# Clip, squares and first base of an RK4 step in halves, and an earlier place for r_new

### What does this kernel compute?

```python
def derivative(q, p, drive):
    dq = q - q ** 3 / 3.0 - p + drive + jnp.tanh(q) @ coupling.T + bias
    dp = EPSILON * (q + ALPHA - BETA * p)
    return dq, dp

def step(q, p, drive):            # RK4, DT = 0.01, four derivatives
    ...
    q = jnp.clip(q + DT / 6.0 * (dq1 + 2 * dq2 + 2 * dq3 + dq4), -20, 20)
    p = jnp.clip(p + DT / 6.0 * (dp1 + 2 * dp2 + 2 * dp3 + dp4), -20, 20)
    return (q, p), q

out = x + swapaxes(scan(step, (cond, cond), swapaxes(x, 0, 1)), 0, 1)
```

### What was edited?

Stage 0 clips the state in two halves, each with its own semaphore. ScalarE squares the clipped state in halves into a new tile `sq_first`. The scaled base `base0_up` is gone: its factor goes into the constants of the cubic (`FIRST_CUBE`, `FIRST_EDGE`), and `prepare` adds to `e0` itself. `r_new` goes ahead of the splits of stage 3, with a wait for `q_ready[1]`, and the cubic of stage 3 is in halves too. ScalarE's wait for `rn_ready` goes. One of four stores to `y_nat` moves from stage 3 to stage 2 of another step, and two waits change places in GpSimd twice.

```diff
@@ -11,7 +11,6 @@
 AX = mybir.AxisListType
 
 DT, EPSILON, ALPHA, BETA, CLAMP = 0.01, 0.08, 0.7, 0.8, 20.0
-TOP_SQUARE = CLAMP * CLAMP
 LO = 2048.0
 H = 0.5 * DT
 
@@ -57,8 +56,15 @@
 THIRD = 11184811 / 2.0 ** 25
 Q2_SHARE = fp32_near((2.0 + R3[3]) / 3.0, 0)[0]
 LAST_SHARE = (1.0 + R3[2]) / 3.0 + (2.0 + R3[3]) / 3.0 - Q2_SHARE + (1.0 + H) / 3.0 - THIRD + (R3[1] - 1.0) / 3.0 + THIRD
-LAST_CUBE, LAST_EDGE = min(((-c, e) for c in fp32_near(H / 9.0, 8) for e in fp32_near(LAST_SHARE / c, 1)),
-                           key=lambda ce: abs(-ce[0] * ce[1] - LAST_SHARE))
+
+def cube_and_edge(near, share):
+
+    return min(((-c, e) for c in fp32_near(near, 8) for e in fp32_near(share / c, 1)), key=lambda ce: abs(-ce[0] * ce[1] - share))
+
+
+LAST_CUBE, LAST_EDGE = cube_and_edge(H / 9.0, LAST_SHARE)
+
+FIRST_CUBE, FIRST_EDGE = cube_and_edge(H / 3.0, 1.0 + H)
 G_TIMES = [1.0, 1.0, 2.0, 1.0 / 3.0]
 
 
@@ -118,10 +124,11 @@
         q_init = sb("q_init", [P, J, B])[:, :, :]
         t_hilo = [sb(f"t_hilo{i}", [P, J, 2, B], fp16) for i in range(2)]
         t_lo_top = sb("t_lo_top", [P, 2])
+        sq_first = sb("sq_first", [P, J, B])[:, :, :]
         pre = sb("pre", [P, J, B])[:, :, :]
         r0 = sb("r0", [P, J, B])[:, :, :]
         r_new = sb("r_new", [P, J, B])[:, :, :]
-        names = ("m_r", "e_r", "y_r", "m_q", "y_q", "e0", "e2", "base0", "base0_up", "lz", "base1", "b2", "base2", "e3", "eq",
+        names = ("m_r", "e_r", "y_r", "m_q", "y_q", "e0", "e2", "base0", "lz", "base1", "b2", "base2", "e3", "eq",
                  "yi", "rz", "rv", "q1_m", "q1_v", "q1_c", "q2_v", "q2_x", "ru", "z", "base3")
         t = {name: sb(name, [P, J, B])[:, :, :] for name in names}
 
@@ -161,16 +168,19 @@
 
         rough_ready, q_ready, th_ready, tf_ready = sems("rough_ready"), sems("q_ready"), sems("th_ready"), sems("tf_ready")
         tl_ready, a_ready, closable = sems("tl_ready"), sems("a_ready"), sems("closable")
-        sq_ready = sem("sq_ready")
-        q_clipped, r_clipped = sem("q_clipped"), sem("r_clipped")
+        sq_ready = sems("sq_ready")
+        q_clipped, r_clipped = sems("q_clipped"), sem("r_clipped")
         m_r_ready, e_r_ready, y_r_ready = sem("m_r_ready"), sem("e_r_ready"), sem("y_r_ready")
         m_q_ready, y_q_ready, eq_ready = sem("m_q_ready"), sem("y_q_ready"), sem("eq_ready")
-        z_ready, base0_up_ready = sem("z_ready"), sem("base0_up_ready")
+        z_ready = sem("z_ready")
         q1_m_ready, q1_v_ready, q1_c_ready = sem("q1_m_ready"), sem("q1_v_ready"), sem("q1_c_ready")
         e0_ready, e2_ready, lz_ready, b2_ready, e3_ready = (sem(f"{n}_ready") for n in ("e0", "e2", "lz", "b2", "e3"))
         base_ready = [sem(f"base{k}_ready") for k in range(K)]
         yi_ready, rz_ready, rv_ready, rn_ready = sem("yi_ready"), sem("rz_ready"), sem("rv_ready"), sem("rn_ready")
         ru_ready, q2_v_ready, q2_x_ready = sem("ru_ready"), sem("q2_v_ready"), sem("q2_x_ready")
+
+        def square_of(k, h):
+            return half(sq_first if k == 0 else sq_ps, h)
 
         def half(ap, h):
             return ap[:, h * HJ:(h + 1) * HJ, :]
@@ -244,7 +254,7 @@
 
             def turn_y(c, j):
                 if j == 0:
-                    pe.wait_ge(q_clipped, CH * (c + 1) + 1)
+                    pe.wait_ge(q_clipped[1], CH * (c + 1) + 1)
                     pe.wait_ge(hd_ready, J * min(c + 2, NCH))
                     if c == NCH - 1:
                         pe.wait_ge(y_ready, J * c)
@@ -358,18 +368,20 @@
                     act.activation(half(tf_ps, h), half(q_at, h), ACT.Tanh,
                                    scale=one_over_s).then_inc(tf_ready[h], 1)
 
+            def squares_of_first(step):
+                for h in range(2):
+                    act.wait_ge(q_clipped[h], step + 1)
+                    act.activation(square_of(0, h), half(q0_of(step), h), ACT.Square, scale=one_over_s).then_inc(sq_ready[h], 1)
+
             def square():
-                act.activation(sq_ps, q_at, ACT.Square, scale=one_over_s).then_inc(sq_ready, 1)
+                act.activation(sq_ps, q_at, ACT.Square, scale=one_over_s).then_inc(sq_ready[1], 1)
 
             act.wait_ge(weights_taken, J)
             for step in range(T):
                 c, s = divmod(step, CH)
                 n = K * step
                 tanhs(n, 0)
-                if step > 0:
-                    act.wait_ge(rn_ready, step)
-                square()
-                act.wait_ge(q_clipped, step + 1)
+                squares_of_first(step)
                 scaled(t["m_q"], q0_of(step), -LAM * MU).then_inc(m_q_ready, 1)
                 act.wait_ge(r_clipped, step + 1)
                 scaled(t["m_r"], r0, -LAM).then_inc(m_r_ready, 1)
@@ -422,8 +434,8 @@
                 if s == 0:
                     pool.wait_ge(hd_ready, J * (c + 1))
                 add(t["e0"], hd_of(step), r0, e0_ready)
+                pool.wait_ge(q_clipped[1], m)
                 pool.wait_ge(e0_ready, m)
-                pool.wait_ge(q_clipped, m)
                 add(t["base0"], q0_of(step), t["e0"], base_ready[0])
                 pool.wait_ge(m_q_ready, m)
                 pool.wait_ge(m_r_ready, m)
@@ -453,8 +465,8 @@
                     pool.wait_ge(q1_v_ready, m)
                     pool.wait_ge(rz_ready, m)
                     add(t["ru"], t["rz"], t["q1_v"], ru_ready)
+                    pool.wait_ge(ru_ready, m)
                     pool.wait_ge(q2_v_ready, m)
-                    pool.wait_ge(ru_ready, m)
                     add(t["rv"], t["ru"], t["q2_v"], rv_ready)
                 pool.wait_ge(q2_x_ready, m)
                 pool.wait_ge(z_ready, m)
@@ -495,8 +507,8 @@
             link(dve.tensor_scalar(q_least, q_least, q_top[:, 0:1], None, ALU.subtract))
             link(dve.tensor_scalar(p_less, cond_ps, -1.0, P0, ALU.mult, ALU.add))
             dve.tensor_scalar(r0, p_less, scales[:, 1:2], None, ALU.mult).then_inc(r_clipped, 1)
-            dve.tensor_scalar(q_init, cond_ps, s_up[:, 0:1], None, ALU.mult).then_inc(q_clipped, 1)
             for h in range(2):
+                dve.tensor_scalar(half(q_init, h), half(cond_ps, h), s_up[:, 0:1], None, ALU.mult).then_inc(q_clipped[h], 1)
                 dve.tensor_scalar(half(rough, h), half(cond_ps, h), s_up[:, 0:1], None,
                                   ALU.mult).then_inc(rough_ready[h], 1)
                 dve.tensor_scalar(half(q_at, h), half(cond_ps, h), s_up[:, 0:1], None,
@@ -508,48 +520,34 @@
                 dve.scalar_tensor_tensor(w_lo[:, k, :], w_hi[:, k, :], -LO, w_up[k % 2][:, :], ALU.mult,
                                          ALU.add).then_inc(weights_taken, 1)
 
-            HALVED = (0, 1, 2)
-
             def clip_q(step):
-                dve.wait_ge(q_ready[1], K * step + 1)
-                dve.scalar_tensor_tensor(q0_of(step), q_at, q_top[:, 0:1], q_least, ALU.min,
-                                         ALU.max).then_inc(q_clipped, 1)
+                for h in range(2):
+                    dve.wait_ge(q_ready[h], K * step + 1)
+                    dve.scalar_tensor_tensor(half(q0_of(step), h), half(q_at, h), q_top[:, 0:1], half(q_least, h), ALU.min,
+                                             ALU.max).then_inc(q_clipped[h], 1)
 
             def split_tanh(n, h):
                 dve.wait_ge(tf_ready[h], n + 1)
                 dve.tensor_tensor_reduce(t_lo(n, h), half(tf_ps, h), t_hi(n, h), LO, 0.0, ALU.subtract, ALU.max,
                                          t_lo_top[:, h:h + 1]).then_inc(tl_ready[h], 1)
 
-            def first_base(step):
-                dve.wait_ge(e0_ready, step + 1)
-                dve.wait_ge(q_clipped, step + 1)
-                dve.scalar_tensor_tensor(t["base0_up"], q0_of(step), 1.0 + H, t["e0"], ALU.mult,
-                                         ALU.add).then_inc(base0_up_ready, 1)
-
-            def cubic(n, k, step, h, of):
-                if h == 0 or k not in HALVED:
-                    dve.wait_ge(sq_ready, n + 1)
+            def cubic(n, k, step, h):
                 if k == 0:
-                    if h == 0:
-                        dve.wait_ge(q_clipped, step + 1)
-                    ins = dve.scalar_tensor_tensor(of(a_ps), of(sq_ps), TOP_SQUARE if step else 3.0e38, of(q0_of(step)),
-                                                   ALU.min, ALU.mult)
-                else:
-                    ins = dve.scalar_tensor_tensor(of(a_ps), of(sq_ps), -LAST_EDGE if k == K - 1 else -3.0, of(q_at),
-                                                   ALU.add, ALU.mult)
-                ins.then_inc(a_ready[h], 1)
+                    dve.wait_ge(sq_ready[h], step + 1 if h == 0 else n + 1)
+                elif h == 0:
+                    dve.wait_ge(sq_ready[1], n + 1)
+                edge = (FIRST_EDGE, 3.0, 3.0, LAST_EDGE)[k]
+                dve.scalar_tensor_tensor(half(a_ps, h), square_of(k, h), -edge, half(q_at if k else q0_of(step), h), ALU.add,
```

(32 more changed lines are left out.)

### What did one profiled run look like?

One profiled execution on the slowest core, in us unless ns is written; L12 is line 12 of the kernel. 1 busy time (PEld: TensorE's weight loads), 2 busy tenths in 40 slices (PEclk: granted clock), 3 DMA queues, 4 the chain that ended last, 5 costly groups with the idle time before them and its releaser, 6 DMA issues.

```text
span 1540.5 us, 103478 instructions
## 1 busy us (share of the span) xinstructions
PE 1274.7 (83%) x37141; PEld 1135.3 (74%) x37141; DVE 1387.6 (90%) x12953; ACT 1194.4 (78%) x8073; POOL 1166.2 (76%) x3842
## 2 busy tenths in 40 slices
PE   5888888888888888888888888888888888888886
PEld 4777777777777777777777777777777777777776
DVE  6999999899999999999999989999889999999997
ACT  5778777777777777777787878777777777777776
POOL 3777777777777777777777777777777777777775
DMA  1000000000000000000000000000000000000000
GB/s 51 5 18 18 18 18 4 18 18 18 18 6 17 18 18 18 18 4 18 18 18 18 5 17 18 18 18 16 7 18 18 18 18 4 18 18 18 11 6 16
DMA packets 9788, 24.47 MB, mean 16 GB/s; under 512 B 548, under 2 KB 552, under 8 KB 9272
## 3 DMA queue, kind: packets, MB, share of 16 engines
q1 hardware_dynamic: 9272, 17.86, 4.5%
HBM read 9.47 MB, written 8.39 MB: 12 GB/s over the span
## 4 chain that ended last, share of the span: by engine, by line
DVE 65%; ACT 24%; issue 10%; PE 1%; DMA 0%; DVEq 0%; ACTq 0%; POOL 0%
ACT t_hilo L355 15%; DVE pre L552 15%; DVE t_hilo L520 14%; DVE rough L560 10%; DVE tf_ps L538 6%; DVE q_at L569 5%; ACT tf_ps L358 5%; DVE q_all L515 4%; DVE r_new L556 4%; DVE tf_ps L535 2%; DVE y_nat L578 2%; DVE base_up L526 1%; ACT hd L343 1%; DVE t_lo_top L520 1%; ACT q_v L350 1%
## 5 line engine op out<-in xcount | busy, mean ns | idle before, releaser
L262 PE MATMUL g_even_low_odd<-t_hilo,w_hi 128*128 128x16 f16 (+1 forms) x12288 | 801.8, 180 | 243.4 <-ACT t_hilo L355 239.9
L262 PEld LDWEIGHTS g_even_low_odd<-t_hilo,w_hi 128*128 128x128 f16 x12288 | 565.6, 105 | 380.1 <-ACT t_hilo L355 377.3
L262 PE MATMUL g_even_low_odd<-t_hilo,w_lo 128*128 128x16 f16 x8192 | 671.3, 174 | 1.6 <-issue 1.6
L355 ACT ACTIVATE t_hilo<-rough 128x32 f16<-128x32 f32 x2048 | 356.5, 221 | 322.4 <-DVE rough L560 280.2
L262 PE MATMUL g_ps<-t_hilo,w_lo 128*128 128x16 f16 x8192 | 478.8, 174 | 1.4 <-issue 1.3
L262 PEld LDWEIGHTS g_even_low_odd<-t_hilo,w_lo 128*128 128x128 f16 x8192 | 456.5, 104 | 1.1 <-issue 1.1
L520 DVE CUSTOM_DVE_ANT_1 t_hilo<-tf_ps,t_hilo 128x32 f16<-128x32 f32 x2048 | 312.3, 189 | 117.7 <-ACT tf_ps L358 117.5
L262 PE MATMUL g_ps<-t_hilo,w_hi 128*128 128x32 f16 x8192 | 411.2, 191 | 0.4
L262 PEld LDWEIGHTS g_ps<-t_hilo,w_lo 128*128 128x128 f16 x8192 | 377.0, 104 | 2.4 <-issue 2.1
L262 PEld LDWEIGHTS g_ps<-t_hilo,w_hi 128*128 128x128 f16 x8192 | 308.6, 107 | 1.4 <-DVE t_lo_top L520 0.7
L358 ACT ACTIVATE tf_ps<-q_at 128x32 f32<-128x32 f32 x2048 | 306.5, 180 | 1.6 <-DVE q_at L569 1.2
(11 more groups left out here) (77 smaller groups left out, 2269.8 us busy)
## 6 DMA issues: line engine op xcount, KB each, us to landing
x_nat<-in_x SPq DMA_DIRECT2D x32, 256.0 KB
out<-y_nat SPq DMA_DIRECT2D x32, 256.0 KB
c_nat<-in_L_cond_coupling SPq DMA_DIRECT2D x1, 1024.0 KB, 5.6
cond_nat<-in_cond SPq DMA_DIRECT2D x1, 32.0 KB, 5.4
bias_nat<-in_L_cond_bias SPq DMA_DIRECT2D x1, 2.0 KB
```

Source lines behind the costliest of these rows:

```text
L262: return pe.matmul(out, w[:, k, j * P:(j + 1) * P], rhs, start=first, stop=False, skip_group_check=True)
L355: act.activation(t_hi(n, h), half(rough, h), ACT.Tanh, scale=one_over_s).then_inc(th_ready[h], 1)
```

### How fast was the old version?

| what | value |
|---|---|
| time, median of 3 (lowest, highest) | 1543.12 us (1543.11, 1543.35) |
| profiled execution: time, span | 1542.67 us, 1540.5 us |
| granted TensorE clock | 1.0 of full speed |
| VectorE busy | 1387.6 us (90%) |
| TensorE busy | 1274.7 us (83%) |
| ScalarE busy | 1194.4 us (78%) |
| GpSimd busy | 1166.2 us (76%) |
| VectorE idle ahead of the split of the tanh (L520) | 117.7 us, ended by ScalarE's tf_ps |
| start of a full-state ScalarE copy to the start of the next | 0.15 us |

### Faster or slower?

Slower: a run takes 1.1% more time than it did.

| | before | after |
|---|---|---|
| time, median (lowest, highest) | 1543.11 us (1542.68, 1543.35), 4 runs | 1560.52 us (1559.80, 1561.12), 4 runs |
| ratio, 95% interval | | 1.0113 (1.0095 to 1.013) |
| profiled execution: time, span | 1542.67 us, 1540.5 us | 1559.8 us, 1557.7 us |
| VectorE / TensorE / ScalarE / GpSimd busy | 90 / 83 / 78 / 76% | 92 / 84 / 78 / 74% |

The change costs 17.4 us, 0.068 us a step. The timeline of the kernel after, all engines, over stage 3 and the next stage 0 of one step without work on x or y, has the lines that answer to the earlier trace rows. The columns are the same; `x2` on a line is two instructions in one row.

The account below looks back on a forecast made before the run. One loop of VectorE and ScalarE was taken to bound the kernel, about 5.85 us a step. Seven steps in eight gain 0.11 us, one loses 0.04: 0.09 a step, times 255 is 23 us, so 1520 us, range 1507 to 1535.

Parts of the forecast that it names:

- r_new fits in VectorE's idle 0.17 us ahead of the split and delays it by 0.03 us: Stage 3: rv ends at 716.13, r_new starts at about 716.16 and holds the split from 716.27 to about 716.30.
- Moving r_new away and halving the cubic saves 0.06 us behind the split: Stage 3: r_new's 0.14 us leaves the place after the cubic, half cubics cost 0.08 us more; stage gain 0.02 us.
- The half clips cost no time, base_up is gone, and stage 0 could close 0.15 us earlier: Stage 0: first clip fits beside the last small close, base_up's 0.14 us of issue goes; VectorE closes some 0.15 us earlier.
- The cubics of stage 0 keep their length: Stage 0: the forecast counted no change in the cubics' length, only base_up's 0.14 us of issue ahead of them.
- ScalarE leaves 0.08 us of slack in stage 0 and then limits it; the gain is 0.09 us: Stage 0: two half squares at 0.12 us replace one of 0.15, slack falls from 0.17 to 0.08 us; gain about 0.09.
- e0 has more time, so no wait arises there: GpSimd's e0: the earlier r_new leaves it more time, so no wait arises; no size given.
- The step in eight with x loses 0.06 us in stage 0: Stage 0, one step in eight: ScalarE also takes x and has no slack; stage about 0.06 us longer, step loses 0.04.
- The strongest way to the other side: rv 0.2 us after r_new's new place, splits wait, half squares fill ScalarE; loses 0.05 us a step, 1556 us; slower 0.06.

Follow-up runs that it names:

- stage 3's part alone: The kernel before with only r_new ahead of the splits and stage 3's cubic in halves; 1562.21 us, ratio 1.0139.

### Why was the prediction wrong?

The forecast was 1520 us, faster by 23; the kernel after takes 1560.5 us, slower by 17.4. The main cause of the loss lies in stage 3. r_new, at its early place ahead of the splits of the tanh, is not done there before GpSimd has finished two sums: rv, which r_new reads, and base3, which runs beside it. The splits, next in VectorE's order, start 0.619 us after the stage's first rounded tanh in place of 0.468. That delay of 0.15 us is as long as the issue time that r_new frees at its old place (0.14 us), so the move pays for nothing, and what the half cubics cost (about 0.07 us) is left as loss: stage 3 lasts 1.540 us in place of 1.455. These two edits alone, made in the kernel before, cost 21.2 us. Stage 0, which was to gain 0.09 us, brought nothing: 1.585 us, before 1.586.

No run had r_new early and the cubic of stage 3 whole, so how the two edits share the loss follows only from this sum. With r_new put back and the half cubics kept, stage 3 still took 1.523 us.

Point by point:

- *r_new fits in VectorE's idle 0.17 us ahead of the split and delays it by 0.03 us.* This is the step that failed for the main cause. The split was delayed by 0.151 us. r_new starts 0.10 us after rv's end (0.436 against 0.335), not 0.03, and takes 0.254 us in place of 0.216, with the split 0.18 us behind its start, not 0.14. When r_new read an earlier sum and waited for no late data, it started at 0.329, took 0.351 us and ended 0.07 us behind base3; the split came at 0.604 and the kernel took 1552.95 us. So r_new's data in time would not have been enough: VectorE was idle in the gap, but GpSimd was busy. At its old place r_new had GpSimd idle beside it. Where both sums end earlier, the step holds: in the one step in eight with x, rv ends at 0.200 us and base3 at 0.476, the split starts at 0.481 where it was 0.450 before, 0.03 us late as forecast, and stage 3 lasts 1.402 us in place of 1.433.
- *Moving r_new away and halving the cubic saves 0.06 us behind the split.* Right in size: from the split to the first close it is 0.701 us in place of 0.756. With the half cubics and r_new at its old place it was 0.825, so the halves cost 0.07 us.
- *The half clips cost no time, base_up is gone, and stage 0 could close 0.15 us earlier.* Wrong, in small part by the clips. From the start of one half clip to the next instruction it is 0.165 us, twice, where the whole clip took 0.215; the first starts 0.10 us earlier, yet the splits start at 0.559 us, before 0.542. A clip reads its upper bound per partition, and halving pays for that twice. With the upper bound as an immediate, which leaves the upper clip out, the half clips took 190 ns in place of 249, stage 0 fell to 1.468 us and the kernel took 1538.2 us, the only variant faster than the kernel before (ratio 0.9982).
- *The cubics of stage 0 keep their length.* Implied without a reason, and wrong; this is what used up the 0.15 us. Without base_up the first cubic starts about 0.14 us earlier (0.778 in place of 0.913), but the second only 0.003 (1.011 in place of 1.014). Before, a cubic read its square from PSUM and took 0.187 us beside GpSimd's base0. Now it reads sq_first and the clipped state, both from SBUF, and takes 0.316 us, ending 0.057 us after base0. With base0 put behind it, it took 0.198 us and stage 0 fell to 1.546 us; that kernel took 1576.4 us, since GpSimd's later sums then held r_new longer.
- *ScalarE leaves 0.08 us of slack in stage 0 and then limits it; the gain is 0.09 us.* The slack allows 0.08 us at most, not 0.09. Its list got longer by more than forecast: y_r starts at 1.395 us in place of 1.252 (0.14, not 0.09), as the second half square waits for the second half clip. In the kernel after it isn't what limits stage 0; VectorE's close is. But the limit is real and near: with base0 put later VectorE was ready at about 1.51 us and the next rounded tanh began at 1.546, one copy's 0.15 us after y_r. The list matters elsewhere too: GpSimd's chain of sums hangs on it and ends in rv. Squares of the unclipped state, which leave ScalarE 0.08 us earlier, moved stage 3 from 1.540 to 1.475 us and the time to 1544.5 us, with stage 0 unchanged.
- *e0 has more time, so no wait arises there.* Right, and worth more than I saw: with r_new put back and all else kept, e0 falls on the first half clip and stretches it from 0.252 to 0.361 us; stage 0 took 1.688 us and the kernel 1583.2 us. Early r_new thus costs in stage 3 and protects the half clips, and the parts of this change do not add up.
- *The step in eight with x loses 0.06 us in stage 0.* Right in sign; it lost 0.14 us (1.647 to 1.785).
- *The strongest way to the other side: rv comes 0.2 us late, each split waits, the half squares fill ScalarE, 1556 us.* The time is close to the 1560.5 us measured, and I gave slower a chance of 0.06, but the closeness is in part luck. rv was not later than I had read it (it ends 0.335 us after the rounded tanh, forecast 0.33), and ScalarE was not full. What I left out is the 0.10 us from rv's end to r_new's start, and what GpSimd does to an instruction of VectorE beside it.

The Trainium skill, page "SBUF — State Buffer", section "Who interferes with whom", states that VectorE shares one of its read ports with GpSimd, as an exclusive lock, and that a VectorE instruction with two SBUF inputs contends with a GpSimd instruction that reads SBUF. This case's traces agree in four places: the first cubic of stage 0 (0.316 us, or 0.198 with base0 elsewhere; 0.187 with one input in PSUM although base0 ran beside it), r_new (0.351 us against 0.216), the first half clip beside e0 (0.361 against 0.252), and, the other way round, base0 itself, which took 0.392 us beside the two-input base_up and takes 0.319 us since base_up is gone. The held instructions end 0.05 to 0.08 us after the sum, less than their own length, so the rows don't show them running wholly after it.

What stays open: no run had both the wait for rv and the hold by base3 gone, so what the early r_new could give at best wasn't measured; nor was a square in PSUM in halves, or the early r_new with a whole cubic.

### What carries over to other kernels?

An idle gap of one engine is only free for an instruction whose data and whose ports are free in it: look at what GpSimd runs in the same gap before a two-SBUF-operand VectorE instruction is put there, and keep one operand in PSUM where a sum must run beside it. Before halving an instruction, read the distance of starts from rows of the same form, per-partition operand included: here two halves of the clip took 0.33 us where the whole took 0.215. When one edit is to pay for another, as r_new's move for the half cubics, measure each alone. In a loop of four engines, ask which engine an earlier or later result reaches last: here 0.117 us gained in stage 0 brought a wait longer by 0.035 us in stage 3, while an earlier chain of GpSimd's sums shortened stage 3 by 0.065 us.

### What did the runs show of the hardware?

- A value read per partition by scalar_tensor_tensor cost about 0.06 us: 249 against 190 ns for 32 elements with an immediate in its place.
- A held VectorE instruction ends about 0.05 us (32 elements) to 0.08 us (64) after the GpSimd sum that held it ends: 0.057 for the cubic, 0.045 for the clip, 0.07 to 0.08 for r_new.
- r_new started 0.10 us after the GpSimd sum that it reads ended (0.436 against 0.335), but 0.04 us after an operand of VectorE's own (726.12 against 726.08).
- GpSimd's rv starts 0.46 us after ru in the kernel before, and 0.47 in the run with stage 3's part alone, where it waits for q2_v first and then for ru; in the six traces with the wait for ru, the later of the two, put first, it starts 0.40 us after ru. The order of two waits seems to be worth 0.06 us; it was not changed alone.
